# Constant rows of the attention stacks written by 8 transfers inside the attention instead of 60 at the head, and two order tables of the attention changed

## The chip, the cores and the metric

The kernel runs on one core of a Trainium2 chip. The metric is the device time of one execution in microseconds (us). A core has five engines that run their own instruction streams and meet only at semaphores: TensorE (PE, matrix multiplies), VectorE (DVE), ScalarE (ACT), GpSimd (POOL) and SyncE (SP). Here SP does nothing but issue transfers (DMAs) and wait for semaphores, in the order in which its program is written, so whatever SP issues or waits for holds up all that stands behind it.

## The reference, cut to what matters

The input is 4 batches of 512 tokens with 128 features. Three blocks follow each other, each added to the running x:

```python
x = x + 0.5 * ffn(layernorm(x))      # 8 experts, each token goes to the one with the highest score
x = x + attention(layernorm(x))      # 16 heads of size 8, causal
x = x + 0.5 * ffn(layernorm(x))

# attention, per head
s1, s2 = q @ k1.T * SCALE, q @ k2.T * SCALE            # causal mask on both
attn = softmax(s1) - sigmoid(lam) * softmax(s2)
attn = attn / max(sum(abs(attn)), 1e-6)
out = attn @ v                                         # then the projection with Wo
```

## The kernel before, in words

**Expert stages.** Tokens are sorted by expert: POOL scatters the normalised rows of X into the DRAM tensor `rows_by_expert` by indirect transfers (line 501, `routing.scatter_pool`), 16 of them. DVE builds a table from the counts per expert (`table_dve`, lines 548 to 567: `cnti` are the counts). SP and ACT then each write four blocks of pad rows behind the experts' rows (`pad`, lines 669 and 670), for which they need `cnti`. When the table, all pads and all scatters are in, SP loads one tile of rows and one expert's weights after the other (`load_tile`, lines 575 to 583), 23 tiles; PE, ACT and DVE work on them, and POOL scatters the results into `rows_by_token`. At the end SP gathers these into `YG` (line 685), four transfers.

**Head of the program.** `setup_sp` issues the loads of inputs and weights, then waits for `pool_set`, the semaphore that POOL raises by one for each of the constants it builds in `setup_pool` (25 of them, `NSET_POOL`), stores padding to DRAM, and then issues the 60 transfers of line 277. After that comes the first expert stage's part of SP. DVE and PE wait for the same count early on.

**Attention.** Work goes by quads: four heads of one batch, 16 quads, each with 11 slots (`SLOTS`). All engines walk the same steps g, a new quad starting every 11 steps, and tables of numbers say how many steps after its start a quad's further work stands. In slot order, PE computes scores into one of three pairs of PSUM banks (`scores_pe`, lines 899 and 915), DVE takes their maxima (`NM`, line 1197), POOL splits the maxima into three bf16 parts (`split_pool`), and at step 13 of the quad (`TURN_MAX`) PE turns them, ACT copies them to `mT` (line 1132) and SP takes them through DRAM: store to `maxima` (line 1467), wait for its landing, two loads into rows 48 to 53 of the quad's stack (line 1470). From step 17 (`SCORES_T`) PE computes the scores again, transposed and with the maxima already subtracted (`scores_t_pe`, line 929); its first slot waits for these loads (`m_in`). ACT takes the exponentials (lines 1077 to 1080), POOL cuts them (line 1329), PE sums them. Logarithms go the same way as the maxima some steps later (`log_sp`, lines 1475 and 1479).

A stack is a pair of 48 (then 54, then 57) rows on the partitions 0 and 64: 48 rows are parts of q, k1 and k2, loaded from DRAM by six transfers a quad (`load_sp`, line 1461), the next six stand for the maxima and three more for the logarithms. On the side of q these nine rows are written for each quad; on the side of k1 and k2 they are constants, ones and zeros that let the maxima or the logarithms count or not. There are 5 stacks (`STACKS`). A new batch's q, k1 and k2 are projected during the batch before (`proj_pe`, `proj_act`, `rest_pool`, `middle_act`, `low_pool` at the steps `NEXT_PROJ`), and SP stores their parts to DRAM (`store_sp`, line 1449), three transfers each.

SP's order in a step is `max_sp`, `log_sp`, `load_sp`, `store_sp`. `load_sp` stands `LOAD_AHEAD` steps ahead of the quad that reads the stack, and waits until PE has done the last transposed work (`scaled_pe`, line 943, step 46) on the quad that had this stack five quads ago.

Of the kernel before, what the change touches and what calls it, by code (L numbers as in the profile page):

```python
# [16 lines left out]
ALU = mybir.AluOpType  # L17
# [3 lines left out]
BF16 = mybir.dt.bfloat16  # L21
# [3 lines left out]
P = 128  # L25
# [52 lines left out]
T_AT = [40, 41, 42, 44, 45, 46]  # L78
U_AT = [t + 2 for t in T_AT]
USUM_AT = [45, 47, 48, 49]  # L80
LOAD_AHEAD = 10
FINISH = 2 * SLOTS + BACK + 2

NEXT_NORM, NEXT_PROJ, NEXT_V = 4, (8, 12, 16), 21
STEPS_B = QPB * SLOTS
OUT_TURN = FINISH + STEPS_B - SLOTS + 2
OUT_PROJ, ROUTE_NORM, ROUTE_SCORE, ROUTE_RANK = OUT_TURN + 2, OUT_TURN + 9, OUT_TURN + 11, OUT_TURN + 19
# [3 lines left out]
def build(nc, x, wq, wk1, wk2, wv, wo, lam, wr, br, w1, b1, w2, b2, out):  # L91
    with ExitStack() as ctx:
# [19 lines left out]
        maskb = sb("maskb", [P, P], BF16)  # L112
        maskTb = sb("maskTb", [P, P], BF16)
        trib = sb("trib", [P, P], BF16)
        zerob = sb("zerob", [P, P], BF16)
        onesb = sb("onesb", [P, P], BF16)

        number = sb("number", [P, NBLK])
# [125 lines left out]
        spare_zero = sem("spare_zero")  # L244
        out_stored = sem("out_stored")

        NSET_POOL = 25

# [6 lines left out]
        def setup_sp(sp):  # L257
            for b in range(BATCH):
                sp.dma_start(X[:, b * BPB:(b + 1) * BPB, :], x[b].rearrange("(t p) d -> p t d", p=P)).then_inc(x_in[b], 16)
            for t, src in enumerate((wq, wk1, wk2, wv, wo)):  # L260
                sp.dma_start(wraw[:, t, :], src).then_inc(small_in, 16)
            sp.dma_start(wr_sb[:], wr).then_inc(small_in, 16)
            sp.dma_start(br_sb[:], br.rearrange("(a e) -> a e", a=1).to_broadcast([P, E])).then_inc(small_in, 16)
            sp.dma_start(lamt[:, 0, :], lam.rearrange("(a e) -> a e", a=1).to_broadcast([P, HEADS])).then_inc(small_in, 16)
            sp.dma_start(braw[:], b1.rearrange("e (c p) -> (e c) p", p=P)).then_inc(small_in, 16)
            load_second(sp)
            sp.wait_ge(pool_set, NSET_POOL)
            sp.dma_start(PAD.rearrange("(k p) d -> p k d", p=P), padding).then_inc(pad_out, 16)
            sp.dma_start(XS[SPARE:SPARE + (PADS - E) * P, :].rearrange("(k p) d -> p k d", p=P), padding[:, E:, :]).then_inc(spare_zero, 16)

            for par in range(2):
                for t in (1, 2):
                    for m in range(3):
                        row = 64 * par + ROWS + PARTS * m
                        src = onesb if (m > 0) == (t == 2) else zerob
                        for sl in range(STACKS):
                            sp.dma_start(stack[row:row + PARTS, sl, t, :, :].rearrange("r h (k n) -> r (h k) n", n=P),  # L277
                                         src[0:PARTS, :].rearrange("r (a n) -> r a n", a=1).to_broadcast([PARTS, 2 * BPB, P])).then_inc(aux_in, 16)

        def setup_pool(pool):  # L280
            n = [0]

# [4 lines left out]
            step(pool.memset(ident[:], 0.0))  # L287
            step(pool.memset(maskb[:], 0.0))
            step(pool.memset(onesb[:], 1.0))
            step(pool.memset(tri8[:], 1.0))  # L290
            step(pool.memset(maskTb[:], 0.0))
            step(pool.memset(zerob[:], 0.0))
            step(pool.memset(VE[:].rearrange("p s j a c -> p (s j a) c"), 0.0))
            step(pool.memset(ones9[:], 0.0))
            step(pool.memset(padding[:, :, 0:D], 0.0))
# [9 lines left out]
            for k in range(2):  # L305
# [3 lines left out]
                                    pattern=[[1, P]], channel_multiplier=-1))  # L309
            step(pool.affine_select(out=tri8[:], in_=tri8[:], compare_op=ALU.is_ge, fill=0.0, base=0,  # L310
                                    pattern=[[1, E], [-1, E]], channel_multiplier=0))
            step(pool.iota(number[:], pattern=[[P, NBLK]], base=0, channel_multiplier=1,
                           allow_small_or_imprecise_dtypes=True))
            step(pool.iota(padding[:, :, D:ROW], pattern=[[P, PADS], [0, 1]], base=BATCH * SEQ, channel_multiplier=1,
# [410 lines left out]
        def attention(residual, x_d, routing):  # L725
# [769 lines left out]
                        store_sp(sp, b, t)  # L1495

            def sp_part(sp):
                for t in range(3):
                    store_sp(sp, 0, t)
                sp.wait_ge(aux_in, 16 * 12 * STACKS)  # L1500
                for n in range(QPB):
                    load_sp(sp, n)
                for g in range(STEPS):
# [173 lines left out]
```

## Time and profile before

| what | us |
|---|---|
| three runs | 760.09, 775.25, 776.89 |
| their median | 775.25 |
| the profiled execution | 766.22 |
| its span on the core | 764.5 |
| first expert stage's first row load (line 575) | at 72.21 |
| first gather of its result (line 685) | at 137.36 |
| second table's counts (line 549) | at 682.67 |

The profile is of one execution, whose time lies between the lowest run and the median. All times in it count from the start of its span. An engine's name with a q (SPq, ACTq) stands for its instruction stream that issues transfers. What stands in brackets at an instruction is the time that its engine sat idle before it, and what ended that wait.

### The profile page before, as it was taken

The page shows a single profiled execution, that of the slowest core. Times are in us where ns is not written, and L with a number is a line of the kernel's source. Part 1 is how long each engine was busy: PE and PEld are TensorE (multiplying, and loading weights), DVE is VectorE, ACT ScalarE, POOL GpSimd, SP SyncE. Part 2 cuts the span into 40 slices and gives each one's busy share as a digit, 9 for nine tenths or more (in the row PEclk, how much of TensorE's full clock was granted, in tenths as well). Part 3 has the DMA queues.
Part 4 walks back from the last instruction along what each step waited for, and adds up shares of the span by engine and source line. Part 5 has one row for each costly group of instructions (what it writes and reads, how often), then busy time and mean ns, then how long its engine had stood idle before and what let it go on. Part 6 is the DMA issues. An engine that isn't in the chain of part 4 may idle for free.

```text
span 764.5 us, 13329 instructions
## 1 busy us (share of the span) xinstructions
PE 530.8 (69%) x4314; PEld 246.8 (32%) x4314; DVE 407.0 (53%) x817; ACT 359.6 (47%) x627; POOL 354.1 (46%) x584
## 2 busy tenths in 40 slices
PE   2400989307888887786888889879879875526882
PEld 2300878102232222222322322322222321115782
DVE  3620222207678784696775855876855664441222
ACT  1000445121567665576666565665654773303441
POOL 5620244221445483563664753563644685531432
PEclk9999999665799997999987966988976996556997
DMA  8511564242310122100103201101100000514664
GB/s 228 102 43 35 147 176 133 63 154 93 127 35 6 36 65 94 36 24 13 36 8 112 80 12 36 35 4 36 33 18 5 5 3 5 148 25 131 166 171 140
DMA packets 51178, 53.84 MB, mean 70 GB/s; under 512 B 9733, under 2 KB 36517, under 8 KB 51109
## 3 DMA queue, kind: packets, MB, share of 16 engines
q1 hardware_dynamic: 48356, 47.32, 21.6%
q0 software_dynamic: 2496, 5.13, 2.0%
q10 hardware_dynamic: 256, 0.53, 0.4%
q8 instruction: 36, 0.59, 0.3%
q14 instruction: 34, 0.27, 0.1%
HBM read 34.93 MB, written 18.71 MB: 70 GB/s over the span
## 4 chain that ended last, share of the span: by engine, by line
PE 38%; SPq 17%; DVE 14%; DMA 12%; POOL 6%; ACT 6%; issue 6%; POOLq 0%; ACTq 0%; DVEq 0%
PE sums L960 7%; DVE NM L1197 7%; SPq L277 6%; SPq L1461 5%; PE pair L599 5%; PE pair L610 5%; DMA maxima<-mT 4%; PE pair L915 4%; DVE arena L1224 4%; PE pair L929 4%; PE pair L899 4%; PE sums L973 3%; PE pair L943 2%; DMA stack<-maxima 2%; ACT arena L1080 2%
## 5 line engine op out<-in xcount | busy, mean ns | idle before, releaser
L1197 DVE TENSOR_REDUCE NM<-pair 128x2 f32<-128x1024 f32 (+3 forms) x176 | 196.1, 1123 | 147.5 <-PE pair L915 146.9
L1080 ACT ACTIVATE arena<-pair 128x1024 f32<-128x1024 f32 (+1 forms) x160 | 150.5, 943 | 72.2 <-PE pair L929 70.5
L1329 POOL TENSOR_SCALAR_AFFINE_SELECT arena<-arena 128x512 f32<-128x512 f32 x128 | 90.0, 711 | 132.1 <-ACT arena L1080 102.5
L1224 DVE TENSOR_TENSOR arena<-arena 128x1024 f32<-128x1024 f32 (+1 forms) x96 | 108.3, 1132 | 19.0 <-POOL arena L1344 19.0
L960 PE MATMUL sums<-arena,VE 128*32 128x128 f32 (+3 forms) x1024 | 106.6, 506 | 5.1 <-POOL arena L1329 2.5
L1089 ACT ACTIVATE arena<-pair 128x1024 f32<-128x1024 f32 (+1 forms) x96 | 84.9, 891 | 29.7 <-PE pair L943 24.8
L662 POOL DMA_INDIRECT rows_by_token<-arena,home x46 | 43.9, 955 | 112.0 <-DVE arena L649 106.4
L929 PE MATMUL pair<-stack 54*128 54x128 bf16 (+3 forms) x512 | 73.0, 335 | 28.9 <-DMA stack<-maxima 23.7
L1344 POOL TENSOR_SCALAR_AFFINE_SELECT arena<-arena 128x256 f32<-128x256 f32 (+1 forms) x96 | 66.3, 692 | 51.9 <-ACT arena L1089 51.7
L915 PE MATMUL pair<-stack 48*128 48x128 bf16 (+3 forms) x512 | 73.5, 336 | 18.5 <-DMA stack<-stacks 18.5
L899 PE MATMUL pair<-maskb,identb 128*128 128x128 bf16 (+2 forms) x352 | 63.9, 268 | 25.0 <-DVE NM L1197 22.2
L632 ACT ACTIVATE arena<-pair,B1T 128x128 f32<-128x128 f32 x184 | 52.4, 367 | 50.7 <-PE pair L599 50.7
L973 PE MATMUL sums<-arena,ones 128*32 128x128 f32 (+3 forms) x512 | 58.7, 538 | 5.2 <-DVE arena L1224 5.1
L610 PE MATMUL pair<-arena 128*128 x368 | 52.3, 286 | 6.6 <-issue 3.8
L599 PE MATMUL pair<-arena 128*128 128x128 f32 x368 | 53.8, 294 | 3.6 <-DMA arena<-in_L_ffn_w_dram 2.7
L641 DVE COPY arena<-pair 128x128 f32<-128x128 f32 x46 | 13.4, 292 | 78.3 <-PE pair L590 78.3
L599 PEld LDWEIGHTS pair<-arena 128*128 128x128 f32 x368 | 48.8, 207 | 5.6 <-DMA arena<-in_L_ffn_w_dram 5.5
L899 PEld LDWEIGHTS pair<-maskb,identb 128*128 128x128 bf16 x352 | 21.1, 100 | 88.5 <-issue 39.0
L610 PEld LDWEIGHTS pair<-arena 128*128 128x128 f32 x368 | 45.5, 195 | 12.3 <-issue 11.9
L590 PE MATMUL pair<-ident,arena 128*128 128x128 f32 x46 | 13.6, 296 | 51.0 <-DMA arena<-rows_by_expert 51.0
L929 PEld LDWEIGHTS pair<-stack 54*128 54x128 bf16 x512 | 21.0, 98 | 67.8 <-issue 45.1
L943 PE MATMUL pair<-stack 57*128 57x512 bf16 (+3 forms) x256 | 37.2, 338 | 7.5 <-ACT arena L1089 5.5
(181 smaller groups left out, 570.7 us busy)
## 6 DMA issues: line engine op xcount, KB each, us to landing
arena<-in_L_ffn_w_dram SPq DMA_DIRECT2D x46, 256.0 KB, 2.8
stack<-stacks SPq DMA_DIRECT2D x96, 96.0 KB
stacks<-parts SPq DMA_DIRECT2D x12, 384.0 KB, 2.5
stacks<-parts SPq DMA_DIRECT2D x12, 256.0 KB, 2.8
arena<-rows_by_expert SPq DMA_DIRECT2D x46, 64.5 KB, 1.9
arena<-rows_by_token SPq DMA_DIRECT2D x8, 256.0 KB, 3.6
stacks<-parts SPq DMA_DIRECT2D x12, 128.0 KB, 2.5
X<-in_L_attn_x_dram SPq DMA_DIRECT2D x4, 256.0 KB, 3.5
```

What stands on the lines that cost most here:

```text
L599: ins = pe.matmul(bank[2 + s][:, c * P:(c + 1) * P], W1[:, s3, c * P:(c + 1) * P], tinT[:, s, :], start=True, stop=True)
L610: ins = pe.matmul(bank[4 + s][:, 0:D], hidT[:, s, c, :], W2[:, bass.ds(e * (FC * D) + c * D, D)], start=c == 0, stop=c == FC - 1)
L899: return pe.matmul(o, identb[:], mask[:].rearrange("p (a c) -> p a c", a=1).to_broadcast([P, n, P]), start=True, stop=False, skip_group_ch ...
L915: ins = pe.matmul(o[:, par, m * W:(m + 1) * W], stack[r, sl, 0, h, i * P:(i + 1) * P], stack[r, sl, 1 + st, h, 0:W], start=False, stop=Tru ...
L929: ins = pe.matmul(o[:, par, m * W:(m + 1) * W], stack[r, sl, 1 + st, h, j * P:(j + 1) * P], stack[r, sl, 0, h, j * P:SEQ], start=True, sto ...
L960: ins = pe.matmul(sums[32 * a:32 * (a + 1), j * P:SEQ], VE[:, n % 2, j, a, 16 - 16 * st:48 - 16 * st], exps(st, n)[:, J_AT[j] + a * W:J_AT ...
L973: ins = pe.matmul(sums[32 * a:32 * (a + 1), j * P:SEQ], ones9[:, n // (NQ - 1), :], exps(0, n)[:, J_AT[j] + a * W:J_AT[j] + (a + 1) * W], ...
L1080: a_.activation(of_pars(st, h, len(items)), o[:, :, 0:len(items) * W], ACT.Exp).then_inc(pair_a, 1)
L1089: a.activation(E2C[:, u % T_SLOTS, 0:2 * cols].rearrange("p (b c) -> p b c", b=2), o[:, :, 0:cols], ACT.Exp).then_inc(pair_a, 1)
L1197: v.tensor_reduce(NM[:, n % 2].rearrange("p (b g i) -> p b g i", b=2, i=BPB)[:, :, at:at + m, w - 1], pair[:, AT_PAIR["s", g] % 3, :, 0:m ...
L1224: v.tensor_tensor(e1, e1, e2c, ALU.max).then_inc(u_d, 1)
L1329: return pool.affine_select(out=e, in_=e, compare_op=ALU.is_ge, fill=0.0, base=0, pattern=[[0, 4], [1, P]], channel_multiplier=-1)
```

## The change

The 60 transfers at the head, each of three rows of one stack, are gone. In their place POOL builds one more constant, `auxb`, of which rows 0 to 2 and 9 to 17 are ones and rows 3 to 8 zeros (one memset and two selections, where the memset of `zerob` is dropped; `NSET_POOL` becomes 27). Eight transfers of nine rows, each for all five stacks, copy it into the stacks at the start of the attention's part of SP, ahead of the first stores. `LOAD_AHEAD` becomes 6 where it was 10, and the projections of a batch stand at the steps 10, 15 and 18 where they stood at 8, 12 and 16; their stores on SP follow four steps behind, so at 14, 19 and 22.

```diff
-LOAD_AHEAD = 10
+LOAD_AHEAD = 6
-NEXT_NORM, NEXT_PROJ, NEXT_V = 4, (8, 12, 16), 21
+NEXT_NORM, NEXT_PROJ, NEXT_V = 4, (10, 15, 18), 21
...
-        zerob = sb("zerob", [P, P], BF16)
+        auxb = sb("auxb", [P, SEQ], BF16)
...
-        NSET_POOL = 25
+        NSET_POOL = 27
...
-            for par in range(2):
-                for t in (1, 2):
-                    for m in range(3):
-                        row = 64 * par + ROWS + PARTS * m
-                        src = onesb if (m > 0) == (t == 2) else zerob
-                        for sl in range(STACKS):
-                            sp.dma_start(stack[row:row + PARTS, sl, t, :, :].rearrange("r h (k n) -> r (h k) n", n=P),
-                                         src[0:PARTS, :].rearrange("r (a n) -> r a n", a=1).to_broadcast([PARTS, 2 * BPB, P])).then_inc(aux_in, 16)
...
+            step(pool.memset(auxb[:], 1.0))
...
-            step(pool.memset(zerob[:], 0.0))
...
+            step(pool.affine_select(out=auxb[:], in_=auxb[:], compare_op=ALU.is_ge, fill=0.0, base=PARTS - 1,
+                                    pattern=[[0, SEQ]], channel_multiplier=-1))
+            pool.wait_ge(pool_set, n[0])
+            step(pool.affine_select(out=auxb[:], in_=auxb[:], compare_op=ALU.is_ge, fill=1.0, base=4 * PARTS - 1,
+                                    pattern=[[0, SEQ]], channel_multiplier=-1))
...
             def sp_part(sp):
+
+                for par in range(2):
+                    for t in (1, 2):
+                        for h in range(2):
+                            row, src = 64 * par + ROWS, 3 * PARTS * (t - 1)
+                            sp.dma_start(stack[row:row + 3 * PARTS, :, t, h, :],
+                                         auxb[src:src + 3 * PARTS, :].rearrange("r (a n) -> r a n", a=1)
+                                         .to_broadcast([3 * PARTS, STACKS, SEQ])).then_inc(aux_in, 16)
                 for t in range(3):
                     store_sp(sp, 0, t)
-                sp.wait_ge(aux_in, 16 * 12 * STACKS)
+                sp.wait_ge(aux_in, 16 * 8)
```

In the changed file the lines between the head and the attention's part of SP have numbers lower by 4 (665 where 669 stood). SP's order at the head, before, from the last store of padding to the first count that is read for the pads:

```order
L269 DMA rows_by_expert<-arena 128x7x129
L277 DMA stack<-onesb 3x8x128 x5
L277 DMA stack<-zerob 3x8x128 x15
L277 DMA stack<-onesb 3x8x128 x15
L277 DMA stack<-zerob 3x8x128 x15
L277 DMA stack<-onesb 3x8x128 x10
L669 TENSOR_LOAD cnti
```

and now:

```order
L268 DMA pad_rows<-arena 128x15x129
L269 DMA rows_by_expert<-arena 128x7x129
L665 TENSOR_LOAD cnti
L665 ISA x2
L666 ISA
L666 DMA rows_by_expert<-pad_rows 16x1032
```

The read of the counts follows the padding at once. SP's order where the first expert stage ends and the attention begins, before (the gathers, then the stores of the first batch's q, then k1):

```order
L685 DMA arena<-rows_by_token 128x4x128 x4
L1449 DMA stacks<-parts 128x3x512
L1449 DMA stacks<-parts 128x2x512
L1449 DMA stacks<-parts 128x512
L1449 DMA stacks<-parts 128x3x512
```

and now:

```order
L681 DMA arena<-rows_by_token 128x4x128 x4
L1499 DMA stack<-auxb 9x5x512 x8
L1445 DMA stacks<-parts 128x3x512
L1445 DMA stacks<-parts 128x2x512
L1445 DMA stacks<-parts 128x512
```

The eight transfers of constants stand between the gathers and the first store. SP's order in a quad that also stores a new batch's parts, before (six loads of a stack, three stores, the maxima out and in, the logarithms out and in):

```order
L1461 DMA stack<-stacks 48x1x1024 x6
L1449 DMA stacks<-parts 128x3x512
L1449 DMA stacks<-parts 128x2x512
L1449 DMA stacks<-parts 128x512
L1467 DMA maxima<-mT 96x128
L1470 DMA stack<-maxima 6x1024 x2
L1475 DMA logarithms<-lT 48x128
L1479 DMA stack<-logarithms 3x1024 x2
```

and now:

```order
L1463 DMA maxima<-mT 96x128
L1466 DMA stack<-maxima 6x1024 x2
L1471 DMA logarithms<-lT 48x128
L1475 DMA stack<-logarithms 3x1024 x2
L1445 DMA stacks<-parts 128x3x512
L1445 DMA stacks<-parts 128x2x512
L1445 DMA stacks<-parts 128x512
L1457 DMA stack<-stacks 48x1x1024 x6
```

Maxima and logarithms now stand ahead of the loads and of the first store. In quads without stores the six loads alone stood ahead of the maxima, and stand behind the logarithms now.

## Rows read from the trace of the kernel before

**Rows 1.** The page's part 4: shares of the chain that ended last, by line.

```profile
PE sums L960 7%; DVE NM L1197 7%; SPq L277 6%; SPq L1461 5%; PE pair L599 5%; PE pair L610 5%; DMA maxima<-mT 4%; PE pair L915 4%; DVE arena L1224 4%; PE pair L929 4%; PE pair L899 4%; PE sums L973 3%; PE pair L943 2%; DMA stack<-maxima 2%; ACT arena L1080 2%
```

**Rows 2.** Line 277 on SP: ns (min/median/max), first and last start in us.

```profile
L277 SPq DMA_DIRECT2D stack<-onesb x30: 703/703/1386, 18.6 to 63.8; - x30
```

**Rows 3.** The chain in order of time, 0 to 80 us: start, us, what.

```profile
64.66 0.81 SPq L669
...
72.21 0.27 SPq L575
```

**Rows 4.** The timeline of the head: start, us, engine, instruction, [idle before].

```profile
1.58 1.38 POOL L293 MEMSET VE<- 128x1536 f32 x1
...
4.97 0.28 POOL L298 TENSOR_SCALAR_AFFINE_SELECT ident<-ident 128x128 f32<-128x128 f32 x1 [0.24 <-POOL mhalf L296]
...
7.82 1.05 POOL L386 TENSOR_TENSOR rstd<-veps,mhalf 128x4 f32<-128x4 f32 x1
...
8.45 5.17 SPq L255 DMA_DIRECT2D arena<-in_L_ffn_b_dram  x1
...
11.20 1.08 DVE L391 TENSOR_SCALAR arena<-X,mv,rstd 128x128 f32<-128x128 f32 x4
...
38.87 0.17 DVE L549 CAST cnti<-cnt 128x8 int32<-128x8 f32 x1
...
43.90 0.96 POOL L501 DMA_INDIRECT rows_by_expert<-arena,slotu  x1 [0.30 <-issue]
```

**Rows 5.** The chain in order of time, 672 to 700 us, the second expert stage.

```profile
682.67 0.18 DVE cnti L549
...
690.70 0.27 SPq L575
```

**Rows 6.** Line 501, the scatters by expert: their transfers' time to landing.

```profile
DMA to landing us min/median/max: 2.3/2.7/7.9
```

**Rows 7.** Groups by line: out<-in, count, busy us, mean ns of one.

```profile
L1329 POOL TENSOR_SCALAR_AFFINE_SELECT arena<-arena 128x512 f32<-128x512 f32 x128 | 90.0, 711 | 132.1 <-ACT arena L1080 102.5
```

**Rows 8.** PE's waits, 170 to 660 us: total us, times, longest us.

```profile
PE pair L929 <- DMA stack<-maxima: 23.7, 9, 4.5
PE pair L899 <- DVE NM L1197: 22.2, 22, 1.6
```

**Rows 9.** The timeline of SP, 135 to 660 us.

```profile
137.36 2.04 SPq L685 DMA_DIRECT2D arena<-rows_by_token  x4
153.13 10.03 SPq L1449 DMA_DIRECT2D stacks<-parts  x9
...
229.80 0.33 SPq L1467 DMA_DIRECT2D maxima<-mT  x1
231.24 0.60 SPq L1470 DMA_DIRECT2D stack<-maxima  x2
...
310.65 4.36 SPq L1461 DMA_DIRECT2D stack<-stacks  x6
315.06 0.45 SPq L1467 DMA_DIRECT2D maxima<-mT  x1
318.55 0.61 SPq L1470 DMA_DIRECT2D stack<-maxima  x2
```

**Rows 10.** The timeline of PE and ACT, one quad's maxima and the next scores.

```profile
311.38 0.26 ACT L1132 CAST mT<-single 96x128 bf16<-96x128 f32 x1
...
320.62 0.46 PE L929 MATMUL pair<-stack 54*128 54x512 bf16 x2 [3.55 <-DMA stack<-maxima]
...
333.72 0.39 PE L915 MATMUL pair<-stack 48*128 48x512 bf16 x2
```

**Rows 11.** Busy us (instructions) of PE, PEld, DVE, ACT, POOL, then clock, DMA share, GB/s.

```profile
317.10:320.60 3.50, 0.00 (x0) 0.01 (x1) 0.73 (x1) 0.00 (x0) 0.97 (x2) 1.00 0.13 34
...
291.00:301.00 10.00, 9.90 (x62) 2.44 (x62) 4.42 (x4) 6.87 (x9) 2.88 (x5) 0.53 0.23 81
...
557.00:567.00 10.00, 9.97 (x62) 2.40 (x61) 4.28 (x4) 6.47 (x8) 4.21 (x7) 0.52 0.04 10
```

## The prediction, made before the changed kernel ran

> **What bounds the kernel now.** I read the chain that ended last first, because it names what stands on the path. Two entries of SP's instruction stream are in it, which do nothing but issue transfers: line 277 (the constants) with 6% and line 1461 (the loads of the stacks) with 5%; the store of the maxima to DRAM has 4% [rows 1]. These are the three things that the change touches, so I then looked at each in its stage.
>
> Head: one issue on line 277 takes 0.703 us, and the first and the last begin at 18.6 and 63.8 us [rows 2]. Only behind them does SP read the counts for the pads, at 64.66, and at 72.21 it begins with the first tile of the expert stage [rows 3]. The counts had been there since 38.87 + 0.17 = 39.04, and POOL issued the last scatter at 43.90 [rows 4]. From then on the stage waits for SP alone: the path is a queue.
>
> Attention: PE's waits say that it stood 23.7 us, in 9 waits of up to 4.5, for the first transposed scores of a quad, whose maxima were not yet in the stack [rows 8]. One of them shows why. ACT had the maxima turned at 311.38 + 0.26 = 311.64 [rows 10]. SP was issuing six stack loads from 310.65 for 4.36 us, so the store of the maxima went out at 315.06 only, and its landing let the next loads go at 318.55, 3.49 us later [rows 9]. In an earlier quad, without stack loads ahead, the same store went out 0.03 us after ACT and its landing took 231.24 - 229.80 = 1.44 us [rows 9]. The quad thus lost 3.4 us to the issue and 2.0 to a landing beside six transfers of 48 rows of 1,024 bf16 numbers. PE waited 3.55 of it [rows 10], and in that stretch PE was busy for 0.00 us of 3.50, ACT for 0.00, DVE for 0.73, POOL for 0.97 [rows 11]: the whole machine stood.
>
> **The head, step by step.** Removed: 60 issues, 64.66 - 18.6 = 46 us of SP [rows 2, 3]. Not all of it comes back, since SP next waits for the counts, which come at 39.04. What follows them I take from the second expert stage, where SP is free: from the start of the counts (682.67) to the first tile (690.70) it takes 8.03 us, with four pads on SP and four on ACT [rows 5]. So the first tile starts at 38.87 + 8.03 = 46.9 and not at 72.21: **25.3 us less**. The other thing that must be in is the last scatter: 43.90 plus a landing of 2.7 (median) gives 46.6, about the same moment; with the longest landing of that line, 7.9, it is 51.8 [rows 6]. So the gain is 25.3, and at least 72.21 - 51.8 = 20.4. The work behind it is the same as before.
>
> The Trainium skill's page "DMA: Bandwidth & Descriptors" (section "Issuing engines are not separate DMA queues") speaks against this term: it calls the sequencer's time to start a transfer "usually small relative to the DMA itself". Here transfers of 6 KB hold SP for 0.703 us each, and by the page the head would give about nothing. The row decides for me.
>
> POOL's added constant: a memset of 512 columns (under the 1.38 us of the 1536 columns on line 293, some 0.46 by width) and two selections of 128x512, each between the 0.28 us of 128x128 on line 298 [rows 4] and the 0.711 us of line 1329 [rows 7]. Together 1.0 to 2.8, I take 0.46 + 2 x 0.71 = 1.9. It delays the first `rstd`, which ends at 7.82 + 1.05 = 8.87, while DVE uses it at 11.20 [rows 4]: 2.3 us of cover, so nothing, and 0.5 us at the upper bound. Beyond the cover it would be paid one for one, since norm and scoring follow.
>
> The eight new transfers: SP ends the gathers at 137.36 + 2.04 = 139.40 and issues the first store of the attention at 153.13, after waiting for POOL [rows 9]. Between lie 13.7 us, hidden behind norm and projection. Nothing in the trace has nine rows by five stacks; the nearest is line 277 itself at 0.703, so 8 x 0.7 = 5.6 us: **nothing** on the path. The row that bounds it from above is line 255, a broadcast that kept SP for 5.17 us [rows 4]: 41.4 in all, 27.7 beyond the cover. The first gather is issued ahead of them, so the norm does not queue behind them.
>
> **The attention, step by step.** Maxima and logarithms go ahead of the stack loads now. The maxima are in the stack some 3.4 + 2.0 = 5.4 us earlier. In the quad shown PE could have gone at 320.62 - 3.55 = 317.07, and ACT's copy at 311.64 plus the undisturbed way (1.44, then 0.60 of issue [rows 9] and an estimated 1.4 for the last landing, as for the store) gives 315.1. The margin is 2.0 us, and the waits vanish: **23.7 us less**, as the whole machine stood in them.
>
> What is late next? The loads. They start when the logarithms are in, an estimated 5 us after ACT's copy, at 316.6; issue takes 4.36, landing some 4 at most, so 325; their quad's first scores run at 333.72 [rows 10]. 8 us of cover, less 3.5 because everything behind the wait comes earlier: they still cost nothing.
>
> The clock: after long waits PE ran 10 us at a granted clock of 0.53 and 0.52 of full speed, near its lower level of 1.2 GHz; this happened three times, at 291, 441 and 557 us, and PE was busy 9.9 of the 10 us [rows 11]. At 2.4 GHz that work takes 9.9 x 0.53 = 5.3 us, so ACT with its 6.5 to 6.9 us of work becomes the bound, and 3.1 a stretch or 9.3 in all could come back. Other low stretches may replace them; I take half, **5 us less**, with 0 and 9 as ends.
>
> New costs: at step 18 ACT's third projection waits for POOL's `low_pool` of the second, which now runs in that very step; and SP's third store stands at step 22, two steps ahead of the maxima at 24. Both happen in three of four batches. Its six blocks of 128x512 bf16 are about what the six loads move that now cost 2.0 in landing, and the maxima have that margin. I take 1 us a batch, **3 us more**, with 0 and 9 as ends.
>
> Sum on the profiled execution: 766.2 - 25.3 - 23.7 - 5 + 3 = 715.2. The profiled time and the three runs (760.09, 775.25, 776.89) have a mean of 769.6, so a run is typically 3 us above the profile: **718**.
>
> **Rivals.** (1) The attention gives nothing: with the wait gone PE waits for DVE, as it already does for 22.2 us in 22 waits [rows 8], or for logarithms and stores. Against it: DVE, ACT and PE stood together. Time: 769.6 - 25.3 = 744.
> (2) The head gives less, as a late scatter holds the first tile at 51.8: 718 + 4.9 = 723. For it, the longest landing; against, the 2.7 of most.
> (3) The rule of the page above holds, and the head's 46 us only stand where something else was late: as a mechanism, the pads' store to DRAM or the scatters end near 72. Against it: they had been issued by 43.90 and land in 2.7. Time: 769.6 - 25.7 = 744, from the attention alone; by that page the transfers themselves would be what counts.
> (4) Slower: the eight transfers each hold SP as long as line 255 does. The first store of q then goes 27.7 us late, with all of the attention behind it, which takes the head's 25.3; if the attention gives nothing as well, 769.6 + 2.4 = 772. It decides the sign only from (13.7 + 25.3) / 8 = 4.9 us an issue on.
>
> **How the numbers follow.** Forecast 0.70, (1) 0.15, (2) 0.08, (3) 0.04, (4) 0.03. The lowest time takes the largest gains from the lowest run: 760.1 - 25.3 - 23.7 - 9 = 702; the upper end takes in (1) and (3) at 744. What is left out is (4) and the tails of the forecast, under 2 in 10. A measurement of this kernel can tell about 2% from no change, so 760 is the line for faster: all cases but (4) lie below, with some doubt for a high run of (1). Faster 0.94, same 0.04, slower 0.02.
>
> **What would show it.** In the changed profile no idle stretch of PE from 39 to 72 us: first row load at 47. Between gathers and first store eight issues of 0.7 us. The store of the maxima right behind ACT's copy, landing in about 1.5 us, and PE's wait for `stack<-maxima` near zero; in its place at most waits for DVE. Higher granted clock between 290 and 570 of the old time scale. I am wrong if first tiles stay later than 52, if PE waits for stacks (line 915) in each quad, or if the waits move to DVE in full.

## The result, and the profile after

The changed kernel took 713.30, 721.91, 715.97 and 723.20 us, a median of **718.94**; the kernel before, with a run beside them, has a median of 770.0. The ratio is **0.9412, with an interval of 0.9343 to 0.9481**. Six more runs of the changed kernel beside experiments gave 0.9403 [0.9348, 0.9458]. (A ratio leaves out single runs that lie well above the fastest of their kernel, so it can differ a little from the quotient of two medians.) The profiled execution is the one of 713.30, with a span of 711.5 instead of 764.5: 53.0 us less.

The span and part 4 (shares of the chain that ended last, by line) of the profile's page of the changed kernel; it answers to [rows 1]:

```profile
span 711.5 us, 13280 instructions
...
DVE NM L1193 8%; PE sums L956 7%; PE pair L595 6%; PE pair L606 6%; DVE arena L1220 5%; PE pair L911 4%; PE sums L969 4%; PE pair L895 4%; PE pair L925 4%; ACT arena L1076 3%; POOL rows_by_expert L497 3%; POOL arena L1325 2%; POOL arena L1340 2%; DMA arena<-in_L_ffn_w_dram 2%; ACT arena L1085 2%
```

SP's stack loads and the transfers of the maxima have left the list. POOL's scatters (L497) and its cut of the exponentials (L1325) stand in it now, and they will matter below.

**Head.** The chain of the changed kernel in order of time (start, us, what) ends with a scatter's landing and then SP; it answers to [rows 3]:

```profile
43.78 3.19 DMA rows_by_expert<-arena,slotu
...
47.05 0.27 SPq L571
48.33 0.38 SPq L576
```

The first tile of the expert stage (line 571 here, 575 before) begins at 47.05 where it began at 72.21 [rows 3]. These lines only read the tile's row number into a register; the load of the rows itself, line 576, starts at 48.33 where it started at 73.48, and the experiments below are compared by it. The last scatter lands at 43.78 + 3.19 = 46.97: it is what the start waits for now. POOL's and DVE's part of the head, from the timeline of the changed kernel (start, us, engine, instruction), answers to [rows 4]:

```profile
6.67 0.60 POOL L303 TENSOR_SCALAR_AFFINE_SELECT auxb<-auxb 128x512 bf16<-128x512 bf16 x1
7.41 0.61 POOL L306 TENSOR_SCALAR_AFFINE_SELECT auxb<-auxb 128x512 bf16<-128x512 bf16 x1
9.46 1.05 POOL L382 TENSOR_TENSOR rstd<-veps,mhalf 128x4 f32<-128x4 f32 x1
...
11.06 1.09 DVE L387 TENSOR_SCALAR arena<-X,mv,rstd 128x128 f32<-128x128 f32 x4
...
38.75 0.17 DVE L545 CAST cnti<-cnt 128x8 int32<-128x8 f32 x1
```

`rstd` ends 1.64 us later than before, at 10.51, and DVE's use of it at 11.06 is not later: the new constant is hidden.

**Attention.** SP's timeline of the changed kernel, at the stage's start and in one quad; it answers to [rows 9]:

```profile
110.79 2.04 SPq L681 DMA_DIRECT2D arena<-rows_by_token  x4
112.88 6.89 SPq L1499 DMA_DIRECT2D stack<-auxb  x8
126.58 10.04 SPq L1445 DMA_DIRECT2D stacks<-parts  x9
...
280.80 0.33 SPq L1463 DMA_DIRECT2D maxima<-mT  x1
282.24 0.61 SPq L1466 DMA_DIRECT2D stack<-maxima  x2
285.21 4.38 SPq L1457 DMA_DIRECT2D stack<-stacks  x6
```

The eight transfers end at 119.77, and SP then still waits until 126.58. The maxima go out first, land in 282.24 - 280.80 = 1.44 us, and the six loads follow behind. Over all 16 quads the landing has a median of 1.4 us (1.4 to 1.5), where it had 3.3 before (1.4 to 4.7). The timeline of ACT and PE shows that nobody waits in this quad, where PE waited 3.55 us before [rows 10]:

```profile
280.51 0.26 ACT L1128 CAST mT<-single 96x128 bf16<-96x128 f32 x1
...
286.12 0.39 PE L925 MATMUL pair<-stack 54*128 54x512 bf16 x2
```

PE's waits from 140 to 620 us of the changed kernel (in all us, times, longest us) answer to [rows 8]:

```profile
PE pair L895 <- DVE NM L1193: 23.2, 25, 1.3
...
PE sums L956 <- POOL arena L1325: 9.1, 4, 3.8
PE pair L925 <- ACT arena L1076: 7.5, 5, 2.7
```

Of the 23.7 us for the maxima 0.5 is left, in one wait, and the wait for DVE has hardly grown. But two waits are new at this size. For POOL's cut there were 1.6 us in 2 waits before, 9.1 in 4 now; for ACT's exponentials (L1076) the transposed scores did not wait before, and they wait 7.5 now. So did the attention gain what the prediction counted? Its length, from the first `NM` to the last, fell from 424.98 to 398.84 us, by **26.1**. The windows of that stage say how (length; busy us and instructions of PE, PEld, DVE, ACT, POOL; granted clock; DMA share; GB/s), first of the kernel before:

```profile
173.75:598.73 424.98, 357.45 (x3012) 117.19 (x3011) 301.88 (x419) 253.75 (x361) 220.00 (x391) 0.86 0.13 42
```

and of the changed one, with one quad from 298 and one from 385 us below it:

```profile
147.07:545.91 398.84, 340.06 (x3012) 114.66 (x3011) 301.87 (x420) 253.57 (x361) 219.66 (x391) 0.90 0.14 45
298.30:322.53 24.23, 21.50 (x208) 6.86 (x204) 19.20 (x25) 16.76 (x23) 14.67 (x27) 0.93 0.10 29
385.40:414.52 29.12, 23.31 (x208) 7.19 (x208) 20.11 (x31) 16.92 (x23) 18.64 (x32) 0.82 0.11 33
```

The same 3012 matmuls take 357.45 - 340.06 = **17.4 us** less, at a granted clock of 0.90 instead of 0.86. PE's idle time, length less busy, fell from 67.5 to 58.8, by **8.8 us** only. In this pair of executions two thirds of the stage's gain is clock, and only one third is waiting that went away. The waits agree: within the stage 23.2 us of waits for the maxima are gone, and 7.5 for POOL's cut (in 2 waits) and 7.5 for ACT have come, neither of which stood in it before, so 8.2 are left. Of the 53.0 us of the whole span the head has 25.2, the attention 26.1, and all the rest 1.7. (The profile models where matmuls end, so the split is rough; that one quad's idle time agrees to 0.01 us in three executions, below, speaks for it.)

### The profile page after: what moved, and what is told of

It is laid out like the page before. It is cut to its first block, busy times and chain, and to the rows that moved or that the text cites. A ratio compares the mean times of both kernels' runs of the same rounds, so it can differ in the third digit from the quotient of the medians.

```text
span 711.5 us, 13280 instructions
## 1 busy us (share of the span) xinstructions
PE 516.0 (73%) x4314; PEld 243.9 (34%) x4314; DVE 406.5 (57%) x817; ACT 359.8 (51%) x627; POOL 354.9 (50%) x586
## 3 DMA queue, kind: packets, MB, share of 16 engines
q1 hardware_dynamic: 47168, 47.32, 23.2%
## 4 chain that ended last, share of the span: by engine, by line
PE 43%; DVE 17%; POOL 13%; ACT 9%; DMA 7%; issue 7%; SPq 3%; POOLq 0%; ACTq 0%; DVEq 0%
DVE NM L1193 8%; PE sums L956 7%; PE pair L595 6%; PE pair L606 6%; DVE arena L1220 5%; PE pair L911 4%; PE sums L969 4%; PE pair L895 4%; PE pair L925 4%; ACT arena L1076 3%; POOL rows_by_expert L497 3%; POOL arena L1325 2%; POOL arena L1340 2%; DMA arena<-in_L_ffn_w_dram 2%; ACT arena L1085 2%
## 5 line engine op out<-in xcount | busy, mean ns | idle before, releaser
L1076 ACT ACTIVATE arena<-pair 128x1024 f32<-128x1024 f32 (+1 forms) x160 | 150.5, 943 | 46.1 <-PE pair L925 43.8
L1325 POOL TENSOR_SCALAR_AFFINE_SELECT arena<-arena 128x512 f32<-128x512 f32 x128 | 92.3, 729 | 105.8 <-ACT arena L1076 77.2
L1220 DVE TENSOR_TENSOR arena<-arena 128x1024 f32<-128x1024 f32 (+1 forms) x96 | 109.3, 1143 | 19.6 <-POOL arena L1340 19.6
L956 PE MATMUL sums<-arena,VE 128*32 128x128 f32 (+3 forms) x1024 | 101.7, 484 | 12.0 <-POOL arena L1325 9.1
L1340 POOL TENSOR_SCALAR_AFFINE_SELECT arena<-arena 128x256 f32<-128x256 f32 (+1 forms) x96 | 63.7, 664 | 56.4 <-ACT arena L1085 56.3
L911 PE MATMUL pair<-stack 48*128 48x128 bf16 (+3 forms) x512 | 70.5, 324 | 18.4 <-DMA stack<-stacks 18.4
L895 PE MATMUL pair<-maskb,identb 128*128 128x128 bf16 (+2 forms) x352 | 62.7, 263 | 24.4 <-DVE NM L1193 23.2
L925 PE MATMUL pair<-stack 54*128 54x128 bf16 (+3 forms) x512 | 68.7, 317 | 13.3 <-ACT arena L1076 7.5
L645 DVE TENSOR_TENSOR arena<-pair,arena 128x128 f32<-128x128 f32 x46 | 13.4, 292 | 47.1 <-PE pair L606 47.1
```

Of the source, the lines that this page charges most:

```text
L895: return pe.matmul(o, identb[:], mask[:].rearrange("p (a c) -> p a c", a=1).to_broadcast([P, n, P]), start=True, stop=False, skip_group_ch ...
L911: ins = pe.matmul(o[:, par, m * W:(m + 1) * W], stack[r, sl, 0, h, i * P:(i + 1) * P], stack[r, sl, 1 + st, h, 0:W], start=False, stop=Tru ...
L925: ins = pe.matmul(o[:, par, m * W:(m + 1) * W], stack[r, sl, 1 + st, h, j * P:(j + 1) * P], stack[r, sl, 0, h, j * P:SEQ], start=True, sto ...
L956: ins = pe.matmul(sums[32 * a:32 * (a + 1), j * P:SEQ], VE[:, n % 2, j, a, 16 - 16 * st:48 - 16 * st], exps(st, n)[:, J_AT[j] + a * W:J_AT ...
L1076: a_.activation(of_pars(st, h, len(items)), o[:, :, 0:len(items) * W], ACT.Exp).then_inc(pair_a, 1)
L1220: v.tensor_tensor(e1, e1, e2c, ALU.max).then_inc(u_d, 1)
```

## The experiments

All runs in one table (a working from records and windows, not a view). Ratios are to the kernel before on the same chip; length, busy and idle time of PE, and clock are those of the attention in the profiled execution, by its windows.

```
kernel                      us      ratio [interval]         length  busy   idle  clock
before                      770.0                            425.0   357.5  67.5  0.86
after                       718.94  0.9412 [0.9343, 0.9481]  398.8   340.1  58.8  0.90
after, again                723.22  0.9403 [0.9348, 0.9458]  404.5   344.5  60.0  0.89
e1 constants only           746.19  0.9684 [0.9609, 0.9759]  427.7   357.2  70.5  0.86
e2 tables only              742.38  0.9637 [0.9589, 0.9685]  400.3   338.3  62.0  0.91
e4 after, old loads         747.06  0.9716 [0.9644, 0.9788]  430.6   359.9  70.7  0.86
e3 after, old projections   714.00  0.9282 [0.9233, 0.9331]  397.7   344.6  53.1  0.89
d1 issue only               750.83  0.9791 [0.9701, 0.9881]  437.4   364.0  73.4  0.84
d2 traffic                  729.58  0.9510 [0.9415, 0.9604]  421.5   357.9  63.6  0.85
e5 eight at the head        726.86  0.9427 [0.9265, 0.9589]  410.4   352.0  58.4  0.87
e6 sixty in the attention   758.91  0.9894 [0.9798, 0.9989]  412.7   352.1  60.6  0.87
c1 e1, waits filled         731.28  0.9520 [0.9461, 0.9580]  411.4   354.3  57.1  0.91
f3 scatters spread          719.73  0.9328 [0.9260, 0.9396]  393.2   339.4  53.8  0.91
f4 e3, scatters spread      707.87  0.9191 [0.9142, 0.9240]  390.4   341.3  49.1  0.90
```

### e1 and e2: the two halves apart

e1 is the changed kernel with the old order in the attention; e2 is the kernel before with the new one.

```diff
 e1, on after:                                e2, on before:
-LOAD_AHEAD = 6                              -LOAD_AHEAD = 10
+LOAD_AHEAD = 10                             +LOAD_AHEAD = 6
-NEXT_NORM, NEXT_PROJ, NEXT_V = 4, (10, 15, 18), 21
+NEXT_NORM, NEXT_PROJ, NEXT_V = 4, (8, 12, 16), 21          (e2: the other way)
```

> The 8 transfers in the attention, with both order tables as before. Theory (two separate queues on SP, each with its own gain): the head's part alone, the first row load at 48 us where it was 73.5, and nothing else: 26 us less than before, a span near 738; PE's wait for stack<-maxima stays near 24 us. Rival (the tables do it all, the head is hidden by scatters and pads): within 5 us of before.

> Both order tables as in the change, the 60 transfers still at the head. Theory: the attention's part alone, 26 us less than before, a span near 739; PE's wait for stack<-maxima near 0, the first row load still at 73 us. Rival (the gains are not separate, the attention only gains because the head's transfers are gone): under 13 us less.

e1 gained 770.21 - 746.19 = 24.0 us, and its first row load (line 576) is at 48.88; the attention kept its length and its waits, here in the view of PE's waits from 140 to 620 us:

```profile
PE pair L925 <- DMA stack<-maxima: 25.3, 9, 4.6
```

e2 gained 27.8 with the head as it was:

```profile
73.58 0.40 SPq L580 DMA_DIRECT2D arena<-rows_by_expert  x1
```

24.0 + 27.8 = 51.8, against 51.1 for both together: the halves add up, and neither hides the other.

### e4 and e3: the loads or the projections

Each puts one of the two moved things back: e4 has `LOAD_AHEAD = 10`, e3 has `NEXT_PROJ = (8, 12, 16)`, and the rest of after.

> The change with LOAD_AHEAD at 10 again, projections at their new steps. Theory (the six stack loads ahead of the maxima are the attention's cost): nearly all of the 26 us of the attention are lost, a span near 735, PE's wait for stack<-maxima 18 us or more. Rival (projections and their stores are half of it): a span near 725.

> The change with NEXT_PROJ at 8, 12, 16 again, LOAD_AHEAD at 6. Theory: three quads get a store ahead of their maxima, against a margin of 2 to 3 us in these quads at most 2 us each: 0 to 6 us above the changed kernel, a span of 711 to 718. Rival (projections are half of the attention's gain): a span near 725.

With the old loads all of the attention's gain is lost, 747.06 with 19.6 us of waits:

```profile
PE pair L925 <- DMA stack<-maxima: 19.6, 9, 3.9
```

I had expected nearly all of it to go, at a span near 735; the span came to 742.9. With the old projections nothing is lost: 714.0, where I had expected 0 to 6 us more than the changed kernel. The interval of e3's ratio lies below both of after's, and PE's idle time is 53.1 us, 5.7 below after. So the order of the loads made the gain, and the projections' move cost a little. What it cost shows in PE's and ACT's timelines of the changed kernel, where the scores wait for ACT in two of the quads in which a projection now stands:

```profile
249.79 0.39 PE L925 MATMUL pair<-stack 54*128 54x256 bf16 x4 [1.82 <-ACT arena L1076]
263.76 0.60 ACT L1098 ACTIVATE parts<-single 128x512 bf16<-128x512 f32 x1 [1.71 <-POOL parts L1313]
265.82 0.59 PE L925 MATMUL pair<-stack 54*128 54x512 bf16 x2 [2.67 <-ACT arena L1076]
...
375.34 0.61 PE L925 MATMUL pair<-stack 54*128 54x512 bf16 x2 [2.67 <-ACT arena L1076]
```

ACT's third projection (L1098) waits there for POOL's low part of the second, as the prediction said under new costs; the next exponentials stand behind it on ACT, and PE waits 2.67 us for them. At 373.29 ACT's third projection waits 1.71 us again, and PE 2.67 behind it. All waits of this kind come to 7.3 to 7.6 us, in 4 or 5 waits, in after, e2, e4, d1, d2, e5, e6 and f3, which have the new projection steps, and to at most 0.8 in before, e1, c1, e3 and f4, which have the old ones.

### d1 and d2: is it the issue or the traffic?

The wait for the maxima had two parts in the prediction, SP's delay in issuing and the landing beside other transfers. d1 puts twelve transfers of one row of 256 bytes ahead of each store of the maxima, d2 two stores of 327 KB each. Both add this work to after, and its data is not used. The excerpt leaves out the scratch tensor and a wait for these transfers behind the attention.

```diff
             def max_sp(sp, n):
                 taken(sp, "max", n)
+                for k in range(12):                                    # d1
+                    sp.dma_start(SCR[n, k:k + 1, :], onesb[0:1, :]).then_inc(spare_zero, 16)
+                for k in range(2):                                     # d2
+                    sp.dma_start(SCR[n, k], WT[:].rearrange("p t d -> p (t d)")).then_inc(spare_zero, 16)
                 sp.dma_start(MD[n % 2].rearrange(...), mT[:, n % 2, :]).then_inc(md_out, 16)
```

> The changed kernel with 12 small transfers (one row of 256 bytes each, to a DRAM scratch that nobody reads) issued by SP ahead of each quad's store of the maxima: issue time without traffic. At about 0.35 us each they hold the maxima back by 4.2 us. In the changed kernel the maxima land 2.0 us (six quads) to 5.6 us before PE needs them. Theory (a delay on SP costs what goes beyond that margin): PE waits for stack<-maxima about 6 x 2.2 plus 2 in the others, 15 us, and the span goes from 711.5 to about 727. Rival (in the kernel before it was the loads' traffic that cost, not the queue): PE's wait under 4 us, span under 716.

> The changed kernel with two large transfers (the projection weights, 327 KB each, to a DRAM scratch that nobody reads) ahead of each quad's store of the maxima: traffic with little issue time. Theory: about 1 us of issue and 2 us more of landing, as beside the six stack loads; 3 us against a margin of 2.0 in six quads: PE waits 6 us, the span grows by 4 to 10 us. Rival (only issue counts): landing stays near 1.5 us and the span within 3 us.

SP's timeline of d1 in one quad:

```profile
296.98 3.48 SPq L1465 DMA_DIRECT2D scratch<-onesb  x12
300.50 0.31 SPq L1466 DMA_DIRECT2D maxima<-mT  x1
301.93 0.60 SPq L1469 DMA_DIRECT2D stack<-maxima  x2
```

and of d2 in the same quad:

```profile
297.28 0.81 SPq L1465 DMA_DIRECT2D scratch<-WT  x2
298.13 0.46 SPq L1466 DMA_DIRECT2D maxima<-mT  x1
300.55 0.61 SPq L1469 DMA_DIRECT2D stack<-maxima  x2
```

Issue alone holds the store back by 3.5 us and leaves its landing at 1.43; traffic hardly holds it back and makes the landing 2.42. PE's waits for the maxima come to 21.6 us in 11 waits in d1 and to 7.2 in 4 in d2. Either alone brings waits back, and the issue's delay the most of them. d1 was a miss in size. I expected some 15 us more; the attention took 437.4 - 398.8 = 38.6 more. The table says where the rest is: idle time grew by 73.4 - 58.8 = 14.6, as expected, and the same matmuls took 23.9 longer at a clock of 0.84. In d2 the waits came to 7.2 where I expected 6, but the landing grew by 1.0 and not 2, and the span by 734.9 - 711.5 = 23.4 and not 4 to 10; 17.9 of that is the busy time of the same matmuls at a clock of 0.85. Its runs (725.79 to 736.67) overlap with after's, so its total is inconclusive, and only its waits and landings tell. From here on I looked at the clock.

### c1: the waits filled with useless work

Theory A: much of what a wait costs is that the clock falls behind it. Theory B: the wait itself is the cost. c1 is e1, with the old order and its waits, and 14 products of 512 columns ahead of the wait in five quads; the quad's own first product overwrites what they write.

```diff
+                    if n in (4, 5, 6, 9, 13):
+                        for k in range(14):
+                            pe.matmul(o[:, 0, :].rearrange(...), identb[:], maskb[:].rearrange(...),
+                                      start=True, stop=True, skip_group_check=True)
                     pe.wait_ge(m_in[n % 2], ...)
```

> The kernel of the constants alone (old tables, PE waits 25.3 us for the maxima), in which PE runs 14 matrix multiplies of 512 columns (about 3 us, results overwritten) ahead of that wait in the quads 4, 5, 6, 9 and 13, where it waits 3.2 to 4.6 us. The maxima arrive when they did. Theory A (part of what the waits cost is the clock that falls after them): PE's named wait falls to about 10 us, TensorE's half-clock time in the attention from 119 us to under 95, and the attention from 428 us to about 416, at 0.4 us for each us of half clock. Theory B (the waits cost their own length and the clock nothing that counts): the attention stays at 424 to 430 us.

Where e1's PE waits 3.60 us and then runs the pair in 0.61,

```profile
327.85 0.61 PE L925 MATMUL pair<-stack 54*128 54x512 bf16 x2 [3.60 <-DMA stack<-maxima]
```

c1's is busy and then runs it in 0.39:

```profile
316.58 3.20 PE L923 MATMUL pair<-maskb,identb 128*128 128x512 bf16 x14
320.26 0.39 PE L930 MATMUL pair<-stack 54*128 54x512 bf16 x2 [0.48 <-DMA stack<-maxima]
```

The attention's windows, of e1:

```profile
150.77:578.43 427.66, 357.21 (x3012) 117.20 (x3011) 302.22 (x419) 253.99 (x361) 219.37 (x391) 0.86 0.13 42
```

and of c1:

```profile
148.33:559.77 411.44, 354.30 (x3082) 121.25 (x3081) 302.20 (x420) 252.93 (x361) 220.84 (x391) 0.91 0.14 43
```

With 70 more products the kernel is 746.19 - 731.28 = 14.9 us faster, and though they ran on two chips, neither the runs (728.55 to 733.64 against 740.45 to 749.43) nor the intervals of the ratios overlap. The 70 take 5 x 3.20 = 16.0 of the busy time, so the other 3012 take 338.3, which is 18.9 less than in e1 and within 2 of after, in this pair of executions. The results of these quads still come when the maxima come; what changed is the clock behind. By the mean granted clock the time at the half clock (1.2 GHz), as a working, is 2 x (1 - 0.86) x 427.7 = 120 us in e1 and 2 x (1 - 0.91) x 411.4 = 74 in c1, where theory A asked for under 95. PE's wait for the maxima is 9.9 us in all, where it forecast about 10. Theory A holds. The Trainium skill's page "TensorE: Matmul & The Clock Gate" (section "HAM oscillation — how this bites in real kernels") describes it so: a wait for a DMA between stretches of matmuls lets the clock fall, and the next stretch starts at the lower one. This case agrees, 0.86 with the waits and 0.91 with the same waits filled.

### e5 and e6: number or place of the constants' transfers

e5 issues the eight transfers at the head, where the sixty were; e6 issues sixty (five slots, twelve each) within the attention, where the eight are. Both have the new order.

```diff
 e5: the loop over par, t, h with its 8 sp.dma_start moved from ahead of q's first store to the head
 e6, in the place of the 8:
+                        for m in range(3):
+                            row = 64 * par + ROWS + PARTS * m
+                            src = onesb if (m > 0) == (t == 2) else zerob
+                            for sl in range(STACKS):
+                                sp.dma_start(stack[row:row + PARTS, sl, t, :, :].rearrange(...),
+                                             src[0:PARTS, :].rearrange(...).to_broadcast(...)).then_inc(aux_in, 16)
```

> The change with its 8 transfers at the head, where the 60 stood, and not in the attention. Theory (the number of issues is what cost, SP has 20 us to spare before the counts come): 8 issues of 0.86 us end near 25.5 us, the counts come at 38.8: span within 4 us of 711.5, first row load still at 48.3. Rival (the place matters, transfers at the head slow the scatters or the norm): 5 us or more above.

> The change with 60 transfers as before, but in the attention's part of SP, ahead of the first stores. Theory (a queue of 60 issues costs wherever it ends after its cover): 60 x 0.745 = 44.7 us from the last gather on, of which 13.7 are covered: the first store of q 31 us later than in the changed kernel, a span near 742; head as in the changed kernel. Rival (in the attention they are hidden): span under 720.

In e5 SP is held at the head for 7.22 us,

```profile
18.95 7.22 SPq L275 DMA_DIRECT2D stack<-auxb  x8
```

and the first row load is at 48.87 (48.33 in after), the first gather at 111.51 (110.79): within 0.8 of after. So the head's gain comes from the number of transfers, not from where they stand. The total does not settle it. I had expected a span within 4 us of 711.5, and 5 or more above it by the rival; the span came to 724.8, which is the rival's number, but the head, where the rival put its cause, is as fast as after's. The median, 726.86, is 8 above after's, with an attention of the same order of work, the same idle time (58.4 against 58.8) and 12 us more of busy time at a clock of 0.87. The interval of its ratio covers both of after's, and the spread below is as large: what the eight transfers cost in all at the head is inconclusive.

e6's SP, at the same place as above:

```profile
113.54 2.05 SPq L676 DMA_DIRECT2D arena<-rows_by_token  x4
115.63 4.01 SPq L1495 DMA_DIRECT2D stack<-onesb  x5
...
160.70 9.26 SPq L1440 DMA_DIRECT2D stacks<-parts  x9
```

The store of q, 126.58 - 110.79 = 15.8 us behind the gather in after, comes 47.2 behind it, so 31.4 later, and PE's first wait for its stacks grows from 18.4 to 49.5 us. I had expected a span near 742, and it came to 761.6; 13.9 us of the difference are the attention, longer than after's by that much, with 12.0 of it in busy time. The cost of the sixty thus moved with them. The page that calls the time to start a transfer "usually small relative to the DMA itself" (the Trainium skill, "DMA: Bandwidth & Descriptors", section "Issuing engines are not separate DMA queues") does not fit here, as the prediction had taken it: the issue time of sixty transfers put the stacks 31.4 us later.

**What three executions of one attention show.** after, after again and e6 have the same order of work in the attention, and lengths of 398.8, 404.5 and 412.7; so have e2 and e5, with 400.3 and 410.4. One quad, the first short window above, stands in e6's windows as

```profile
339.83:368.13 28.30, 25.57 (x208) 7.32 (x204) 19.26 (x25) 16.76 (x23) 13.97 (x27) 0.76 0.08 25
```

and in after again as

```profile
303.58:330.45 26.87, 24.13 (x208) 7.13 (x204) 19.32 (x25) 16.75 (x23) 13.73 (x27) 0.81 0.09 26
```

Idle time is 2.73, 2.73 and 2.74 us. The same 208 matmuls take 21.50, 25.57 and 24.13 at a mean clock of 0.93, 0.76 and 0.81. Nothing in the quad's work differs. Spread alone does not make the gain, though: over the whole attention the 3012 matmuls take 338.3 to 352.1 us in these five executions, and 357.2 to 359.9 in the three with the old order of the loads and so with its waits (before, e1, e4). So the clock's share of the gain is between 5 and 22 us by the pair that one takes, and 17.4 is one pair's. What decides whether the clock falls there in one execution and not in another was not found.

### f3 and f4: the wait that took the place of the maxima

In two quads (the window at 385 us is one) the wait for the maxima, 3.5 us before, had gone, and the quad was hardly shorter. POOL's timeline of the changed kernel shows why: four scatters of the routing stand in a row ahead of the cut that PE's sums need.

```profile
394.12 0.72 POOL L493 COPY xn_r<-number 128x4 f32<-128x4 f32 x1
395.13 1.12 POOL L497 DMA_INDIRECT rows_by_expert<-xn_r,slotu  x1 [0.29 <-POOL xn_r L493]
396.55 0.96 POOL L497 DMA_INDIRECT rows_by_expert<-xn_r,slotu  x1 [0.30 <-issue]
...
400.04 1.81 POOL L1325 TENSOR_SCALAR_AFFINE_SELECT arena<-arena 128x512 f32<-128x512 f32 x3
```

PE's timeline there:

```profile
401.32 1.08 PE L956 MATMUL sums<-arena,VE 128*32 128x128 f32 x16 [3.75 <-POOL arena L1325]
```

In the kernel before, PE waited for the maxima while POOL issued the same four scatters, the last until 441.40, and the next sums behind it did not wait for POOL:

```profile
440.44 0.96 POOL L501 DMA_INDIRECT rows_by_expert<-xn_r,slotu  x1 [0.30 <-issue]
440.75 0.61 PE L929 MATMUL pair<-stack 54*128 54x512 bf16 x2 [3.53 <-DMA stack<-maxima]
...
443.49 1.08 PE L960 MATMUL sums<-arena,VE 128*32 128x128 f32 x16
```

f3 issues one scatter every second step instead of four in one, but for the last batch, whose four stay together; f4 does the same on e3, so with the old projection steps. The excerpt leaves out the change to `scatter_pool` itself, which now takes the numbers of the scatters to issue.

```diff
-                b = batch_at(g, ROUTE_RANK + 5)
-                if b is not None:
-                    done(pool, "rT", b)
-                    routing.scatter_pool(pool, b, 1)
+                for j in range(BPB):
+                    b = batch_at(g, ROUTE_RANK + 5 + 2 * j)
+                    if b is not None and (j == 0 or b < BATCH - 1):
+                        if j == 0:
+                            done(pool, "rT", b)
+                        routing.scatter_pool(pool, b, 1, [j] if b < BATCH - 1 else range(BPB))
```

> The changed kernel, with the four scatters by expert that POOL issues in one step in the quads 10 and 14 (4.9 us in a row, behind which PE waits up to 3.8 us for a cut) put on every second step. Theory (in these quads the wait for the maxima turned into a wait for POOL, so the gain was given back there): the wait of the sums for POOL falls from 9.1 to under 3 us, 4 to 9 us less than the changed kernel. Rival (another wait stands right behind): within 2 us.

> The same with NEXT_PROJ at 8, 12, 16 again. Theory (the moved projections cost 2 to 5 us in the quads 5 and 9 and bring nothing): 2 to 6 us less than the kernel with spread scatters alone, the fastest of all, 704 to 712. Rival (the projections' move is a gain once POOL is freer): no faster than it.

f3's window of the quad that took 29.12 us:

```profile
386.81:410.22 23.41, 20.23 (x208) 6.78 (x208) 20.79 (x31) 16.71 (x24) 19.43 (x31) 1.00 0.14 41
```

The quad is 5.7 us shorter, 2.6 in idle time and 3.1 in busy time at the full clock; the wait for POOL's cut fell from 9.1 to 2.6 us in all. PE's idle time in the attention fell from 58.8 to 53.8. The forecast of 4 to 9 us less is not shown by the total: the interval of f3's ratio, 0.9260 to 0.9396, overlaps with that of after on the same chip, 0.9348 to 0.9458. So f3 is inconclusive as a total and clear in the quads. f4 is the fastest kernel of the study: 707.87, 15.4 below after's 723.22 on the same chip, and none of its runs (702.63 to 709.62) overlaps with one of after's; 704 to 712 was forecast. Against f3 I had expected 2 to 6 us less; the ratios, 0.9191 and 0.9328, are about 10 us apart. Its idle time is the lowest, 49.1 us.

## Why the prediction was right, point by point

The time was right: 718 against 718.94. The head's sum was right term by term. The attention's came out right by luck, from two terms that were mis-sized in opposite directions.

- **Head, 25.3 less:** 72.21 - 47.05 = 25.2, and e1 alone gained 24.0. The two ends that the prediction called about the same moment, pads and scatter, came out so, the scatter last with a landing of 3.19. The landing of 7.9 (rival 2) did not happen, and rival 3 is refuted by e1, where the head's gain came alone, and by e6, where the cost moved with the sixty transfers.
- **POOL's constant, hidden:** two selections of 0.60 and 0.61, both under the 0.71 taken, and a memset of 0.53. `rstd` was 1.64 later, under the cover of 2.3.
- **Eight transfers, hidden:** 6.89 us or 0.86 each with the gaps between them, taken at 0.7; the cover of 13.7 held them. Rival 4, with its 4.9 an issue, was far off.
- **Attention, 23.7 + 5 - 3 = 25.7 less:** 26.1, but not made up so. The step that was mis-sized is "the waits vanish: 23.7 us less, as the whole machine stood in them". The waits did vanish, and the machine did stand; but PE's idle time fell by 8.8 only. Two quads changed a wait of 3.5 for one of 3.75 behind POOL's four scatters (f3 shows it). Rival 1 had another wait in the place of this one, but named only DVE, the logarithms and the stores, and the prediction had not looked at POOL. And PE waits 7.5 us in five places for ACT, which is the term of new costs, taken at 3 with 9 as its end. Its mechanism was right, ACT's third projection behind POOL's low part; the price was not 1 us a batch but 2.67 in two of the batches, with 2.2 more in three other waits. The other half of that term, SP's third store ahead of the maxima, cost nothing that the waits show. e3 and f4 show that this cost is the moved projections' and can be had back.
- **Clock, 5 less:** 17.4 in the profiled execution, beyond the 9 given as an end. This was the other mis-sized term. The prediction read three windows of 10 us as what could come back. c1 shows, in its pair of executions, that the clock behind the waits alone is worth 18.9 us of PE's busy time. The end was taken from how far ACT would become the bound in those three stretches, and all other stretches at a low clock were left out: by the mean clock of 0.86 the attention before had some 2 x 0.14 x 425 = 119 us at the half clock, of which the three windows hold 29.
- That the two errors cancel (some 12 us too much for waits and new costs, 12 too little for the clock) is luck: nothing in the prediction ties the two. In executions with a lower clock the sum is less: after again gained 425.0 - 404.5 = 20.5 in the attention, and e5 and e6, with after's order of work, have an attention of 410.4 and 412.7, so 14.6 and 12.3 less than before.

## What to carry to other kernels

On a queue that issues in order, count the issues and look at what stands behind them: bulk loads go behind a small store that an engine waits for, and many small transfers of constants are to be made into few. Price a stall of TensorE as its idle time and the slower clock behind it, and split every measured gain into busy time of the same matmuls and idle time before believing its cause; compare with several executions of one order of work before a difference of 10 us means anything. When a wait is taken away, go along the other engines' instruction streams at the moment to which the work now moves, to find who is not yet ready there.

## What of the hardware was not expected

- 70 useless products made the kernel 14.9 us faster (c1).
- One order of work took 398.8 to 412.7 us in the attention in five executions, with an idle time of 58.4 to 62.0 us; in one quad the same 208 matmuls took 21.50 to 25.57 us with 2.73 of idle time.
- Small transfers hold SP for very different times: at the median of one issue 0.249 us for one row of 256 bytes (d1), 0.703 for line 277 [rows 2], 0.787 for nine rows in five stacks (line 1499). A store behind 655 KB of other stores landed in 2.42 us instead of 1.43 (d2).
